# Row tiles of continued buckets copied to a fixed place before the products of two sums

**Profiler page.** One profiled execution on the slowest core, in us unless ns is written; L12 is line 12 of the kernel. 1 busy time (PEld: TensorE's weight loads), 2 busy tenths in 40 slices (PEclk: granted clock), 3 DMA queues, 4 the chain that ended last, 5 costly groups with the idle time before them and its releaser, 6 DMA issues. The chain is left out here.

```text
span 4261.2 us, 97154 instructions
## 1 busy us (share of the span) xinstructions
PE 2874.1 (67%) x33372; PEld 2394.9 (56%) x33373; DVE 2373.3 (56%) x5708; ACT 812.3 (19%) x2097; POOL 2186.0 (51%) x2408
## 2 busy tenths in 40 slices
PE   4666664777777749999951466666459964666663
PEld 3545552666666638888841355555447753555553
DVE  7777776666666635555523466666420025666664
ACT  1222221333333321112110111111100011111111
POOL 1777771555555616767640377777000005777770
PEclk6555555666666665555555555555555555555555
DMA  2422211444444415655676244444024403333340
GB/s 69 138 75 70 67 52 47 141 141 141 141 141 140 137 56 156 167 162 164 171 75 17 71 100 100 100 100 96 5 60 121 119 25 92 96 98 95 98 90 9
DMA packets 452992, 419.99 MB, mean 99 GB/s; under 512 B 267719, under 2 KB 313420, under 8 KB 452704
## 3 DMA queue, kind: packets, MB, share of 16 engines
q1 hardware_dynamic: 374922, 339.92, 30.0%
q0 software_dynamic: 68096, 66.33, 7.5%
q10 hardware_dynamic: 9686, 9.60, 0.7%
HBM read 309.26 MB, written 106.34 MB: 98 GB/s over the span
## 5 line engine op out<-in xcount | busy, mean ns | idle before, releaser
L1575 POOL DMA_INDIRECT attend_pass_rows<-mix_values,attend_pass_rec x440 | 445.8, 1013 | 142.8 <-issue 140.8
L1575 POOL DMA_INDIRECT attend_pass_rows<-keys_values,attend_pass_rec x440 | 446.4, 1015 | 130.7 <-issue 125.6
L686 POOL DMA_INDIRECT by_dst<-dst_edges_rec,dst_edges_slot x416 | 429.6, 1033 | 140.1 <-issue 139.2
L686 POOL DMA_INDIRECT by_src<-src_edges_rec,src_edges_slot x416 | 403.7, 970 | 137.1 <-issue 136.5
L686 POOL DMA_INDIRECT by_pair<-pair_edges_rec,pair_edges_slot x416 | 400.7, 963 | 133.1 <-issue 133.1
L1566 POOL MEMSET attend_pass_gate<- 128x2 f32 x2 | 0.2, 99 | 731.7 <-POOLq L111 731.7
L1590 PE MATMUL attend_pass_bank<-attend_queries,attend_pass_turned 128*128 x2640 | 348.7, 234 | 7.4 <-issue 5.2
L1590 PEld LDWEIGHTS attend_pass_bank<-attend_queries,attend_pass_turned 128*128 128x128 bf16 x2640 | 274.5, 104 | 70.3 <-issue 9.5
L1596 PE MATMUL attend_pass_bank<-all_ident,attend_pass_logits 128*32 128x128 f32 (+1 forms) x110 | 42.5, 387 | 381.7 <-DVE attend_pass_logits L1838 201.2
L1172 DVE TENSOR_TENSOR sort_dst_hot<-all_firsts,all_lane_quads 128x1024 bf16<-128x1024 bf16 x157 | 109.0, 695 | 286.8 <-PE sort_dst_made_src L1132 286.8
L1117 ACT CAST sort_dst_held_dst<-sort_dst_made_dst 128x512 bf16<-128x512 f32 x261 | 152.7, 585 | 504.6 <-PE sort_dst_made_dst L1132 504.6
(11 more groups left out here) (641 smaller groups left out, 7270.2 us busy)
## 6 DMA issues: line engine op xcount, KB each, us to landing
blocks_into_dst<-sort_dst_held_dst SPq DMA_DIRECT2D x130, 256.0 KB, 2.1
blocks_into_src<-sort_dst_held_src SPq DMA_DIRECT2D x130, 256.0 KB
sort_src_held<-blocks_into_dst SPq DMA_DIRECT2D x130, 256.0 KB
gcn_sum_held<-blocks_into_src SPq DMA_DIRECT2D x130, 256.0 KB, 2.8
sort_pairs_key_rows<-pair_edges_key_rows SPq DMA_DIRECT2D x52, 512.0 KB
sort_dst_key_rows<-dst_edges_key_rows SPq DMA_DIRECT2D x52, 512.0 KB
sort_src_key_rows<-src_edges_key_rows SPq DMA_DIRECT2D x52, 512.0 KB
edge_terms<-sort_src_terms SPq DMA_DIRECT2D x110, 128.0 KB
```

Of the source, the lines that this page charges most:

```text
L686: nc.gpsimd.indirect_dma_start(out=out, out_offset=bass.IndirectOffsetOnAxis(ap=e.place[:, c:c + 1], axis=0), in_=e.rec[:, c, :], in_offse ...
L1575: nc.gpsimd.indirect_dma_start(out=w.rows[b][:, u, :], out_offset=None, in_=table, in_offset=bass.IndirectOffsetOnAxis(ap=rec[b][:, u, 0:1 ...
```

**Starting point.**

| what | before |
|---|---|
| median of 3 runs | 4261.19 us (4260.78 to 4265.11) |
| profiled execution, its own time | 4263.2 us |
| its span | 4261.2 us |
| PE busy, of the span | 2874.1 us, 67% |
| VectorE (DVE) busy | 2373.3 us, 56% |
| GpSimd (POOL) busy | 2186.0 us, 51% |
| ScalarE (ACT) busy | 812.3 us, 19% |
| products of the second sum, first to last start | 1603.6 to 2193.8 us |
| products of the third sum, first to last start | 3147.8 to 3439.2 us |

**Computes.**

```python
def _sage(x, src, dst, Wn, bn, Wr):
    msg = x[src]
    agg = jax.ops.segment_sum(msg, dst, num_segments=N)
    deg = jax.ops.segment_sum(jnp.ones((src.shape[0],), x.dtype), dst, num_segments=N)
    mean = agg / jnp.maximum(deg, 1.0)[:, None]
    return mean @ Wn + bn + x @ Wr
...
w = deg_inv_sqrt[row] * deg_inv_sqrt[col]
msgs = features[col] * w[:, None]
propagated = jax.ops.segment_sum(msgs, row, num_segments=num_nodes)
```

**Patch.** In the second and third sum, ScalarE copies the eight row tiles of a continued octet (three parts of 64 columns each) to one of three fixed buffers, up to two continued octets ahead. The products read that buffer, so TensorE loads one set of registers, for the output's columns, and not two. The first sum is left as it is. To make room, the buffer `tall` is 128 wide in the first layer and allocated again at 196 afterwards.

```diff
@@ -1032,25 +1032,61 @@
     return {g * OCTETS // count: g for g in range(count)}
 
 
-def add_octet(nc, pairs, parts, acc, block, o, into, between=None):
+def add_octet(nc, pairs, parts, acc, block, o, into, between=None, rows=None):
 
 
     (later, first, n), sums = octet(o), flat(acc[:])
     if later:
         to, frm = (nc.values_load_multi_w_load_instructions(pairs.offsets[0:1, c, first:first + U], engines=[mybir.EngineType.PE], min_val=0, max_val=(NT - 1) * D,
-                                                            skip_runtime_bounds_check_because="the columns of one of the tiles")[1] for c in (into, 1 - into))
+                                                            skip_runtime_bounds_check_because="the columns of one of the tiles")[1] if c == into or rows is None else None
+                   for c in (into, 1 - into))
     for j in range(n):
         if j == n // 2 and between:
             between()
         for part in range(3):
             if later:
-                last = nc.tensor.matmul(sums[:, bass.ds(to[j], D)], block[:, j, :], parts[:, part, :, :].rearrange("p t f -> p (t f)")[:, bass.ds(frm[j], D)],
-                                        start=False, stop=True, skip_group_check=True)
+                of = parts[:, part, :, :].rearrange("p t f -> p (t f)")[:, bass.ds(frm[j], D)] if rows is None else rows[:, j, part, :]
+                last = nc.tensor.matmul(sums[:, bass.ds(to[j], D)], block[:, j, :], of, start=False, stop=True, skip_group_check=True)
             else:
                 ends = divmod(first + j, NT)[::-1]
                 last = nc.tensor.matmul(sums[:, ends[into] * D:(ends[into] + 1) * D], block[:, j, :], parts[:, part, ends[1 - into], :],
                                         start=False, stop=True, skip_group_check=True)
     return last
+
+
+class LaterRows:
+
+
+
+    COPIES = 3
+
+    def __init__(self, at, nc, pairs, parts, into):
+        self.nc, self.pairs, self.frm = nc, pairs, 1 - into
+        self.source = parts[:].rearrange("p c t f -> p c (t f)")
+        self.rows, self.picked = [at.sb(f"later_rows{b}", [P, U, 3, D], BF16) for b in range(self.COPIES)], at.sem("later_picked")
+        self.octets = [o for o in range(OCTETS) if octet(o)[0]]
+
+    def act(self, act, n, used):
+        if n >= self.COPIES:
+            act.wait_ge(used, self.octets[n - self.COPIES] + 1)
+        first = octet(self.octets[n])[1]
+        _, at = self.nc.values_load_multi_w_load_instructions(self.pairs.offsets[0:1, self.frm, first:first + U], engines=[mybir.EngineType.Activation], min_val=0, max_val=(NT - 1) * D,
+                                                              skip_runtime_bounds_check_because="the columns of one of the tiles")
+        for j in range(U):
+            last = self.nc.scalar.copy(self.rows[n % self.COPIES][:, j, :, :], self.source[:, :, bass.ds(at[j], D)])
+        last.then_inc(self.picked, 1)
+
+    def pe(self, pe, o):
+        if not octet(o)[0]:
+            return None
+        n = self.octets.index(o)
+        pe.wait_ge(self.picked, n + 1)
+        return self.rows[n % self.COPIES]
+
+    def ahead(self, o):
+
+        n = sum(later < o for later in self.octets) + self.COPIES - 1
+        return n if o in self.octets and n < len(self.octets) else None
 
 
 def sort_and_multiply(nc, name, k, e, r, out, filled, fills, pairs, parts, acc, blocks):
@@ -1190,9 +1226,10 @@
 
     COPIES = 4
 
-    def __init__(self, at, nc, blocks):
+    def __init__(self, at, nc, pairs, parts, into, blocks):
         self.nc, self.blocks = nc, blocks.rearrange("(o p) w -> o p w", p=P)
         self.held = [at.sb(f"held{b}", [P, U, P], BF16) for b in range(self.COPIES)]
+        self.later = LaterRows(at, nc, pairs, parts, into)
         self.loaded, self.used = [at.sem(f"held_loaded{b}") for b in range(self.COPIES)], at.sem("held_used")
 
     def sp_load(self, sp, o):
@@ -1208,10 +1245,18 @@
             sp.wait_ge(self.used, o + 1)
             self.sp_load(sp, o + self.COPIES)
 
+    def act_start(self, act):
+        for n in range(self.later.COPIES - 1):
+            self.later.act(act, n, self.used)
+
+    def act(self, act, o):
+        if self.later.ahead(o) is not None:
+            self.later.act(act, self.later.ahead(o), self.used)
+
     def pe(self, pe, pairs, parts, acc, o, into, between=None):
         b = o % self.COPIES
         pe.wait_ge(self.loaded[b], 16 * (o // self.COPIES + 1))
-        add_octet(self.nc, pairs, parts, acc, self.held[b], o, into, between).then_inc(self.used, 1)
+        add_octet(self.nc, pairs, parts, acc, self.held[b], o, into, between, self.later.pe(pe, o)).then_inc(self.used, 1)
 
 
 def sort_and_sum(nc, name, k, e, r, out, filled, fills, pairs, parts, acc, blocks, into, terms):
@@ -1225,7 +1270,7 @@
         before_bank, look_bank = at.ps("before_ps", [P, BANK]), at.ps("look_ps", [P, BANK])
         fixed = before_bank[:, BANK - 2 * P - 32:BANK]
         placing = Placing(at, nc, k, e, r, before_bank, look_bank, fixed, False)
-        held = HeldBlocks(at, nc, blocks)
+        held = HeldBlocks(at, nc, pairs, parts, into, blocks)
         terms.buffers(at)
         moved = [at.gather_sem(f"moved{b}") for b in range(2)]
         gated, fixed_in = at.sem("gated"), at.sem("fixed_in")
@@ -1255,7 +1300,9 @@
             terms.act_start(act)
             for g in range(2):
                 placing.act(act, g, g)
+            held.act_start(act)
             for o in range(OCTETS):
+                held.act(act, o)
                 if o in slots and slots[o] + 2 < G:
                     placing.act(act, slots[o] + 2, slots[o] % 2)
                 if o in halves:
@@ -1319,6 +1366,12 @@
             held.sp_start(sp)
             for o in range(OCTETS):
                 held.sp(sp, o)
+
+        @block.scalar
+        def _(act):
+            held.act_start(act)
+            for o in range(OCTETS):
+                held.act(act, o)
 
         @block.tensor
         def _(pe):
...
-            tall = sb("tall", [P, NT, 196])
...
+            with ExitStack() as sage_out:
+                tall = Stage(nc, sage_out, "sage").sb("tall", [P, NT, P])
...
+        tall = sb("tall", [P, NT, 196])
```

More of the change, by code:

```diff
@@ L2327, in build, with hidden0, own0 @@
                     scale_sums(nc, "sage1_mean", acc, scale, summed)
-            tall = sb("tall", [P, NT, 196])
[L2329 to L2341, removed]
+            with ExitStack() as sage_out:
+                tall = Stage(nc, sage_out, "sage").sb("tall", [P, NT, P])
+                linear(nc, "sage1", k, wide, c.sage1, P, c.sage1_bias, tall)
+                def hidden0(o):
+                    v, step, tmp = o.v, o.step, o.tmp
+                    step(v.tensor_scalar(wide[:], tall[:, :, 0:P], 0.0, None, ALU.max))
+                node_stage(nc, "hidden0", k, hidden0)
+                linear(nc, "sage2", k, wide, c.sage2, P, c.sage2_bias, tall)
+                def own0(o):
+                    v, step, tmp = o.v, o.step, o.tmp
+                    step(v.tensor_tensor(x[:], x[:], tall[:, :, D:P], ALU.add))
+                    split_in_three(step, v, tall[:, :, 0:D], thirds, tmp[:])
+                node_stage(nc, "own0", k, own0)
             with ExitStack() as sums:
```

**Outcome.** The kernel now needs 3.8% less time.

The changed kernel takes 4100.02 us (median of 4 runs, 4094.71 to 4108.84) against 4260.98 us of before (median of 4 runs): a ratio of 0.9623, 95% interval 0.9605 to 0.9642. The profiled execution, the fastest of the four, has a span of 4092.8 us, 168 us less than that of before.

What follows compares the result with a forecast made beforehand. The prediction took TensorE, with ScalarE's copies nearly as slow, to pace the third sum and GpSimd's scatters to limit the second. Savings of 84 + 36 = 120 us gave 4141 us, range 4105 to 4190 us.

Steps and rivals of the forecast that it cites:

- The main cause: Third sum: PE alone sets the pace; octets with two register addresses take 3.37 us, fixed ones 1.47 us.
- The step that failed: Third sum: a continued octet loses about 1.9 us at the old trace's rates; sum from 291 to about 207 us.
- 97 us of saving: Third sum: 52 continued octets, each losing about 1.9 us, before anything is taken off for ScalarE's copies.
- 13 us were given back to ScalarE: Third sum: ScalarE nearly sets the pace, so 84 us of the 97 us are taken as saving.
- the 372 ns bound: Time of a 256-column ScalarE copy, used to price eight 192-column copies an octet at most about 3 us.
- give back 50 us in the second: Second sum: PE waits for edge terms' copies queued behind ScalarE's new ones, about 1 us per continued octet, 50 of 97 us.
- The second sum's new limit: Second sum: GpSimd's scatters take 551 us; their 56.8 us slot wait is the most to win; stage ends 36 us sooner.
- The rival: Register-addressed copies cost about 0.75 us, ScalarE over 6 us an octet; third sum near 310 us, 4300 us; slower: chance 0.02.

**Why the prediction was right in direction and too small in size.**

**The main cause was named rightly.** The forecast said that the third sum, which runs on TensorE alone, is slowed by the register that addresses each product's input. That is shown: with the copies made but the input still read through a register, the kernel took 4281.7 us (4262.45 us before, run beside it) and the third sum 296 us; with the change in the third sum alone it took 4140.33 us and that sum 161 us. With products that read fixed tiles of the old operand and no register for it, the sum took 164 us, so the operand's new place is not the cause. The register operations fell from 1248 to 416 a sum. An octet of continued buckets (24 products) went from 3.37 us to about 1.1 us.

**The step that failed is the clock.** The third sum was priced wholly at the rate of the old trace: 1.50 us for an octet with only its output in a register, 1.47 us for a fixed one. That gave 97 us of saving, of which 13 us were given back to ScalarE, so 84 us, with 207 us left. The sum took 162 us, 129 us less than the 291 us of before, because TensorE's granted clock rose from 0.58 to 0.97, from mostly 1.2 GHz to nearly all 2.4 GHz. Fixed octets, which the change does not touch at all, fell from 1.47 to 0.87 us. By these rows I estimate that the clock gives 79 x 0.60 = 47 us on the fixed octets and 52 x 0.40 = 21 us on the continued ones (1.50 to 1.10 us), 68 us together; waits for block loads, 25.3 us and nearly nothing before, take some of it back. From the forecast's 207 us this makes 207 - 68 + 25 = 164 us, but that it comes so near the 162 us is in part luck, as the 13 us for ScalarE in it answer to nothing measured. Counted from the new rows alone, 79 x 0.87 + 52 x 1.10 = 126 us of products and 40.2 us of idle time before them make 166 us, somewhat too much because octets overlap a little. The old trace held a hint: the clock stood at 0.67 or 0.70 in some stretches of this sum, so TensorE had 2.4 GHz for a part of them.

**That the register-addressed octets kept the clock low was tested.** In the kernel before, with the third sum's fixed octets put ahead of the continued ones, the fixed phase had a granted clock of 0.96 and 0.87 us an octet, and the continued phase 0.50. So the register-addressed octets mixed in between had kept the fixed ones at the low clock. With one product in three of the continued octets read through a register again, the clock stood at 0.67 to 0.76 in between and the sum at 228 us. ScalarE's work beside TensorE and the buffers' places do not raise it: with them and the old reads it stood at 0.57 to 0.60. What is not separated is whether it is the wider spacing of those products that counts or their register operations as such; every run that changed one changed the other.

The Trainium skill, in "TensorE: Matmul & The Clock Gate", section "Part 1: The HAM clock gate", says that the low clock is the default and that activity of the array releases the throttle. The traces agree with the direction: with octets of products 0.14 us apart in the third sum, alone or among others, the clock stood at 0.50 to 0.58; without them, it stood at 0.96 to 0.97, with products 0.04 us apart. The profile's busy share did not follow: it was 94% at a clock of 0.58 and 76% at 0.97.

**ScalarE was overpriced.** A copy of 192 columns took 347 ns, close to the 372 ns bound, but eight of them took 2.12 us together, as they overlap, and not 3 us or 3.5 us with register work. The forecast had ScalarE nearly setting the third sum's pace, and expected its copies to help give back 50 us in the second. With the copies left out and fixed row tiles read in their place, the kernel took 4096.02 us beside 4100.02 us and the second sum 545 us in both. Their cost on the path is nothing that can be measured.

**The second sum's new limit was named rightly, its size nearly.** The forecast was that GpSimd's 551 us of scatters take over there, with 57 us of waits at most to be won, and that the stage ends 36 us sooner. The 36 us do not follow from the forecast's own terms: 97 us less the 50 us that come back are 47 us, and with them the sum would have been 131 us and the time 4130 us, still too high. The stage ended 45 us sooner: 590 to 545 us. GpSimd's waits for slots fell from 56.8 to 24.0 us, of which 17.9 us are one wait at the start, and its issue time by 8.8 us, which the forecast had taken as fixed. TensorE's saving beyond that went into its own new waits: it now idles 59.8 us for a comparison on VectorE, where it was 9.4 us. No run changed GpSimd's work, so that it sets the length of this stage is read from these rows and not tested.

**The rival fell.** The way to the slower side was a register-addressed copy at 0.75 us, for 4300 us in all; the copy took 0.35 us.

**What bounds the third sum now** is the turn-round of its four load buffers. With eight buffers it took 135 us and the kernel 4071.61 us, with the waits for loads down to 1.5 us.

**What to carry to other kernels.**

In this kernel a register in the address of a small product's input cost TensorE an operation for every product, where one on the output alone, held over three products, cost a third of that; copying the operands to a fixed place on an idle engine was free. When a change makes TensorE's stream denser, price it at both clocks: if neighbours that the change leaves alone run at 1.2 GHz, they may come up to 2.4 GHz with it. Then check who feeds the faster stream; here twice the load buffers gave another 28 us. Where products need registers, keep others without them ahead, so that the loads run beside them: with the 52 octets in a row, TensorE stood idle for 1.2 us between them.

**What the runs showed of the hardware.**

- In the third sum the granted clock did not follow the recorded busy share. It was 0.50 with register-addressed octets alone (4.53 us for 24 products and the gap), 0.58 with fixed octets mixed in (94% busy), 0.67 to 0.76 with one product in three by register, 0.96 to 0.97 with none (71% and 76% busy).
- A load of eight registers took 0.59 us on TensorE's queue. Two of them left TensorE idle for 1.20 us between two register-addressed octets, but for about 0.3 us behind a fixed octet, over whose products they ran. The same 52 octets thus cost 236 us in a row and, by 291 us less 79 fixed octets at 1.37 to 1.47 us, about 175 to 183 us in the mixed order.
- Eight ScalarE copies of 128x192 in bf16, each recorded with 347 ns and addressed by a register, took 2.12 us in a row, 0.25 us from one start to the next.
- Block loads of 256 KB in the third sum moved 213 GB/s with four buffers and 253 to 257 GB/s with eight, at a DMA share of 0.71 and of 0.78 to 0.81.
